# Layer normalizations of the last layer moved from VectorE to ScalarE

**Trace summary.** How to read it: one execution, slowest core, us unless ns; L and a number is a source line. 1 busy time by engine, 2 the same in 40 slices (tenths; PEclk the granted TensorE clock), 3 DMA queues, 4 the chain that set the end, 5 groups by cost and what they waited for, 6 DMA issues and landing times.

```text
span 1087.3 us, 18767 instructions
## 1 busy us (share of the span) xinstructions
PE 857.5 (79%) x6874; PEld 524.2 (48%) x6874; DVE 628.8 (58%) x1956; ACT 459.4 (42%) x796; POOL 346.9 (32%) x461
## 2 busy tenths in 40 slices
PE   4788888978667338989988878982798898999883
PEld 2344444456555125668776764441244444444442
DVE  3554565445276764657576658881655665565642
ACT  2555665833222304534211115662145544554561
POOL 2011113423362652335444433763111212221111
PEclk8888898989787657889798968996589999998996
DMA  9200000012321100000000000002222122212200
GB/s 355 80 2 1 1 2 11 21 52 78 91 65 33 33 1 3 1 2 1 1 1 1 1 1 0 2 0 90 80 74 70 56 69 77 65 57 65 79 14 19
DMA packets 41175, 44.94 MB, mean 41 GB/s; under 512 B 3412, under 2 KB 34260, under 8 KB 40660
## 3 DMA queue, kind: packets, MB, share of 16 engines
q1 hardware_dynamic: 38046, 38.70, 10.9%
q0 software_dynamic: 2048, 4.20, 1.3%
q10 hardware_dynamic: 986, 0.79, 0.2%
HBM read 26.76 MB, written 16.52 MB: 40 GB/s over the span
## 4 chain that ended last, share of the span: by engine, by line
PE 47%; DVE 21%; POOL 13%; issue 7%; ACT 6%; DMA 4%; SPq 2%; POOLq 0%; ACTq 0%; DVEq 0%
PE BANK L2401 3%; PE BANK L216 3%; PE BANK L308 3%; DVE shared L2499 3%; DVE xn L196 2%; PE BANK L2377 2%; PE BANK L2383 2%; PE BANK L2359 2%; PE BANK L1659 2%; DVE arena L382 2%; POOL f_in L923 2%; PE BANK L2365 2%; PE BANK L1052 2%; SPq L2228 2%; PE BANK L1023 2%
## 5 line engine op out<-in xcount | busy, mean ns | idle before, releaser
L2499 DVE TENSOR_REDUCE shared<-BANK 128x6 f32<-128x768 f32 x128 | 121.7, 952 | 100.0 <-PE BANK L2365 99.8
L360 ACT ACTIVATE shared<-BANK 128x1024 f32<-128x1024 f32 x128 | 125.3, 1025 | 89.6 <-PE BANK L291 89.2
L2594 ACT ACTIVATE z_mem<-BANK 128x768 f32<-128x768 f32 x128 | 103.3, 810 | 96.6 <-PE BANK L2383 95.1
L308 PE MATMUL BANK<-shared,arena 128*32 128x256 f32 x1024 | 75.4, 416 | 0.2 <-ACT shared L360 0.2
L2359 PE MATMUL BANK<-W 128*128 128x256 bf16 x256 | 54.7, 299 | 22.3 <-issue 14.9
L291 PE MATMUL BANK<-arena 32*128 32x256 bf16 x512 | 49.5, 288 | 10.1 <-ACT shared L360 7.1
L2685 POOL COPY shared<-shared 128x16 f32<-128x16 f32 x16 | 3.7, 229 | 167.3 <-DVE shared L2499 167.3
L2377 PE MATMUL BANK<-W 128*128 128x256 bf16 x256 | 50.9, 281 | 7.5 <-DVE tmp L2312 6.8
L2401 PE MATMUL BANK<-z_mem,W 128*32 128x256 f32 (+1 forms) x1024 | 51.1, 342 | 1.0 <-ACT z_mem L2594 1.0
L2365 PE MATMUL BANK<-arena 51*128 51x256 bf16 (+1 forms) x512 | 46.9, 265 | 0.0
L891 ACT ACTIVATE arena<-BANK 128x256 f32<-128x256 f32 x46 | 17.7, 384 | 68.8 <-PE BANK L750 68.8
(11 more groups left out here) (325 smaller groups left out, 1974.3 us busy)
## 6 DMA issues: line engine op xcount, KB each, us to landing
z_dramq<-arena SPq DMA_DIRECT2D x16, 192.0 KB, 2.3
z_dramk<-arena SPq DMA_DIRECT2D x16, 192.0 KB, 2.6
arena<-z_dramq SPq DMA_DIRECT2D x32, 96.0 KB
f_in<-f_none SPq DMA_DIRECT2D x2, 1472.0 KB, 23.3
arena<-z_dramk SPq DMA_DIRECT2D x30, 96.0 KB
arena<-f_in SPq DMA_DIRECT2D x10, 256.0 KB, 3.7
f_out<-arena SPq DMA_DIRECT2D x10, 256.0 KB, 2.4
W<-w_dram SPq DMA_DIRECT2D x1, 2291.5 KB, 11.3
```

The lines of the kernel that those rows point to most:

```text
L308: last = pe.matmul(BANK[32 * strip:32 * strip + 32, 4 + p, b * SEQ:(b + 1) * SEQ], a_v[p][:, at:at + WIN], a_w[(2 * m + q) % RING_W][:, r, ...
L360: act.activation(a_w[n % RING_W].rearrange("p r k s -> p (r k s)"), BANK[:, 2 * (n % 2):2 * (n % 2) + 2, :].rearrange("p b s -> p (b s)"), ...
L2499: dve.tensor_reduce(z_mx[S % 2][:, d, :, :], BANK[:, k:k + 2, 0:P + SEQ].rearrange("p r (m c) -> p r m c", m=3), AX.X, ALU.max).then_inc(z ...
L2594: act.activation(z_e[:, n % RING_E, :, :], BANK[:, k:k + 2, 0:P + SEQ], ACT.Exp).then_inc(z_exp, 1)
```

**Starting point.**

- median of 3 runs: 1093.78 us (1091.92 to 1099.84)
- profiled execution, own time: 1089.15 us
- its span: 1087.3 us
- TensorE matmul busy: 857.5 us (79%)
- VectorE busy: 628.8 us (58%)
- ScalarE busy: 459.4 us (42%)
- GpSimd busy: 346.9 us (32%)
- granted TensorE clock, mean: 0.86

**Task.**

```python
x = x + _L3_attn_ref(_layernorm(x, axis=-1), w_in, w_out)
x = x + _L3_ffn_ref(_layernorm(x, axis=-1), weight, aux1, aux2, bias)

def _L3_attn_ref(x, w_in, w_out):          # 16 heads of 8 channels
    q, k, v = to_heads(split(einsum('ble,fe->blf', x, w_in)))
    scores = einsum('bhqd,bhkd->bhqk', q, k) / sqrt(8) + alibi_bias   # causal
    ctx = einsum('bhqk,bhkd->bhqd', softmax(scores), v)
    return ctx @ w_out.T

def _L3_ffn_ref(x, weight, aux1, aux2, bias):
    return tanh(x @ weight @ aux1 @ aux2 + bias)
```

**Change tried.** Six normalizations of the attention (units 2 to 7) and eight of the feed-forward go from VectorE to ScalarE: a tile is written as `Identity(scale * x + bias)` with scale = 1/sqrt(var + eps) and bias = -mean * scale. The bias (`shift`) is made by GpSimd with two more small multiplications for each unit. On each engine's program: VectorE's turns in slots 11 and 14 of 16 go, ahead of that slot's maximum; ScalarE gets them in the same slots, behind that slot's exponential. Two waits of the old form go, and one wait on GpSimd for the normalization two units before (or one, in the feed-forward) comes in.

```diff
-            def z_normal(dve, u):
-                dve.wait_ge(ln_rstd, z_ln(u) + 1)
-                dve.wait_ge(ln_tp, z_ln(u - 2) + 1)
-                dve.wait_ge(z_mid, u - 1)
-                dve.wait_ge(z_lo, u - 1)
+            def z_normal_act(act, u):
+                act.wait_ge(ln_rstd, z_ln(u) + 1)
+                act.wait_ge(ln_tp, z_ln(u - 2) + 1)
+                act.wait_ge(z_lo, u - 1)
                 for t in range(TU):
-                    last = dve.scalar_tensor_tensor(xn[u % 2][:, t, :], X[:, u * TU + t, :], mv[u % 2][:, t, 0:1],
-                                        rstd[u % 2][:, t:t + 1].broadcast_to([P, C]), ALU.subtract, ALU.mult)
+                    last = act.activation(xn[u % 2][:, t, :], X[:, u * TU + t, :], ACT.Identity,
+                                          bias=shift[u % 2][:, t:t + 1], scale=rstd[u % 2][:, t:t + 1])
                 last.then_inc(ln_norm, 1)
+
+            def z_root(pool, u):
+                pool.wait_ge(ln_norm, z_ln(u - 2) + 1)
+                n_root(pool, z_ln(u), u % 2)
...
# VectorE's slots
-                    if s >= 27 and s % 16 == 11:
-                        last_normal((s - 27) // 16)
...
-                    if s % 16 == 14 and 2 <= s // 16 + 3 < UNITS:
-                        z_normal(dve, s // 16 + 3)
...
# ScalarE
+                def last_normal(u):
+                    act.wait_ge(ln_rstd, t_ln(u) + 1)
+                    if u:
+                        act.wait_ge(ln_tp, t_ln(u - 1) + 1)
+                    for t in range(TU):
+                        last = act.activation(t_xn[:, t, :], X[:, u * TU + t, :], ACT.Identity,
+                                              bias=t_shift[:, t:t + 1], scale=t_rstd[:, t:t + 1])
+                    last.then_inc(ln_norm, 1)
...
                     if 0 <= s < SLOTS:
                         exps(s)
+                    if s >= 27 and s % 16 == 11:
+                        last_normal((s - 27) // 16)
+                    if s % 16 == 14 and 2 <= s // 16 + 3 < UNITS:
+                        z_normal_act(act, s // 16 + 3)
...
# GpSimd
-                def rsqrt(n, out, var):
+                def last_root(u):
+                    n = t_ln(u)
                     pool.wait_ge(ln_mom, n + 1)
-                    pool.tensor_tensor(out, var, eps[:, :], ALU.add).then_inc(ln_eps, 1)
+                    if u:
+                        pool.wait_ge(ln_norm, t_ln(u - 1) + 1)
+                    pool.tensor_tensor(t_shift[:, :], t_mv[:, :, 0], minus[:, :], ALU.mult)
+                    pool.tensor_tensor(t_rstd[:, :], t_mv[:, :, 1], eps[:, :], ALU.add).then_inc(ln_eps, 1)
                     pool.wait_ge(ln_eps, n + 1)
-                    pool.tensor_tensor(out, out, half[:, :], ALU.pow).then_inc(ln_rstd, 1)
+                    pool.tensor_tensor(t_rstd[:, :], t_rstd[:, :], half[:, :], ALU.pow).then_inc(ln_pow, 1)
+                    pool.wait_ge(ln_pow, root_at(n))
+                    pool.tensor_tensor(t_shift[:, :], t_shift[:, :], t_rstd[:, :], ALU.mult).then_inc(ln_rstd, 1)
```

More of the change, by code:

```diff
@@ L170, in n_rsqrt, with root_at, n_root @@
             pool.tensor_tensor(rstd[p][:, :], rstd[p][:, :], half[:, :], ALU.pow).then_inc(ln_rstd, 1)
-        def n_root(pool, n):
-            p = n % 2
+        def root_at(n):
+            return n - (UNITS * LAYERS.index("L2_ffn") + 2) + 1
+        def n_root(pool, n, p=None):
+            p = n % 2 if p is None else p
             pool.wait_ge(ln_mom, n + 1)
@@ L178, in n_root @@
             pool.tensor_tensor(rstd[p][:, :], rstd[p][:, :], half[:, :], ALU.pow).then_inc(ln_pow, 1)
-            pool.wait_ge(ln_pow, n - (UNITS * LAYERS.index("L2_ffn") + 2) + 1)
+            pool.wait_ge(ln_pow, root_at(n))
             pool.tensor_tensor(shift[p][:, :], shift[p][:, :], rstd[p][:, :], ALU.mult).then_inc(ln_rstd, 1)
@@ L2150, in build @@
             t_stats, t_mv, t_rstd = sb("t_stats", [P, TU, 6]), sb("t_mv", [P, TU, 2]), sb("t_rstd", [P, TU])
+            t_shift = common([P, TU])
             t_xn, t_xT, t_y = common([P, TU, C]), common([P, UT]), common([P, TU, C])
@@ L2537, in last_stats @@
                     last.then_inc(ln_mom, 1)
[L2539 to L2546, removed]
                 def last_bias(u):
@@ L2701, in z_pool @@
                     if s >= 25 and s % 16 == 9:
-                        rsqrt(t_ln((s - 25) // 16), t_rstd[:, :], t_mv[:, :, 1])
+                        last_root((s - 25) // 16)
                     if s % 16 == 12 and 2 <= s // 16 + 3 < UNITS:
-                        u = s // 16 + 3
-                        rsqrt(z_ln(u), rstd[u % 2][:, :], mv[u % 2][:, :, 1])
+                        z_root(pool, s // 16 + 3)
                     if s >= 33 and s % 16 == 1:
```

**Effect.** Change in run time: +3.6%.

| | before | with the change |
|---|---|---|
| median of 4 runs | 1096.24 us (1091.92 to 1099.84) | 1123.91 us (1116.19 to 1129.27) |
| profiled execution, own time | 1089.15 us | 1116.19 us |
| ratio | | 1.0355, 95% interval 1.0278 to 1.0433 |

What follows compares the result with a forecast made beforehand. It took TensorE, running its program in order, to set the last layer's pace: 16 us lost, 5 us freed and some 2 us given back, net about 9 us slower, so 1103 us, with a range of 1093 to 1114.

Steps and rivals of the forecast that it cites:

- four copies: One normalization on ScalarE in the last layer, four operations behind an exponential: 1.6 us, from the form ScalarE already ran.
- 9.6 us of waits at the context transposes: Slots 11: normalizations ahead of the maxima copy delay the context transposes by 1.6 us in six places, 9.6 us.
- 6 us at the projection: Slots 14: normalizations ahead of the context copy delay the projection in five places, about 1.2 us each, some hidden.
- VectorE's relief: Last layer: fewer VectorE operations free TensorE's waits by some 4 us, plus perhaps 1 us in the pipeline's fill.
- the lead that VectorE and GpSimd win while TensorE stands: Last layer: a stalled TensorE lets VectorE and GpSimd get ahead, giving back some 2 us.
- The last unit's own chain: End of the last layer: the chain of the last unit grows by about half a microsecond.

**Why the prediction missed.**

**The measured cause.** On ScalarE eleven of the fourteen normalizations stand ahead of two copies that TensorE waits for in order, the copy of the maxima in six places (slots 12 of every 16) and the context copy in five (slots 15). TensorE's waits behind them grew from 6.0 to 15.2 us and from 6.4 to 12.1 us, and behind these waits its clock fell more often to 1.2 GHz: from the first exponential of the last layer to the last, TensorE stood 13.9 us longer and was busy 14.7 us longer with the same 2806 matmul instructions. Moved behind the same two copies, the normalizations cost nothing that can be measured: 1093.26 us against 1093.09 before, ratio 1.0045 (0.9989 to 1.0102). Idle operations of the same shape put into the fourteen places of the kernel before, with VectorE's and GpSimd's programs untouched, cost as much as the change: 1125.11 us.

**Right: what stands behind whom.** The prediction took four copies as 1.6 us on ScalarE, from the form that ran there before, and counted 9.6 us of waits at the context transposes and 6 us at the projection. The trace has 1.63 us for four copies, and 9.2 and 5.7 us. The Trainium skill, page "ScalarE: Activation LUTs", section "What ACT_TABLE_LOAD costs", gives fixed parts for an ACTIVATE, 93 ns more for each pointer operand, and an overlap of neighbours; an estimate by it for 128 columns with two such operands is 480 ns for one and 1.64 us for four. The trace agrees: 482 ns and 1.63 us.

**Wrong: what is given back.** It set 5 us for VectorE's relief and 2 us for the lead that VectorE and GpSimd win while TensorE stands. The score matmuls' wait for the maxima fell by 2.2 us, from 2.4 to 0.2, and that is all that the matmuls' waits show of these 7 us. With the idle operations on ScalarE and VectorE's work as it was, it fell to 0.9 us, so most of it came from the lead and not from the relief; and that kernel's 1125.11 us against 1123.91 with the change leave no worth of the relief that can be measured. One place was left out: in the last slots the feed-forward's transposes now wait 1.6 us for ScalarE. The last unit's own chain, behind the last exponential, grew from 23.5 to 24.0 us, the half microsecond that was set for it. By the waits of the matmuls between the first and the last exponential the net is 9.2 + 5.7 + 1.6 - 2.2 = 14.3 us, not 9; TensorE's idle time there grew by 13.9.

**The step that failed most: the clock was left out.** The sum added idle time alone, 9 us net, and put the pace of the matmuls behind the waits at nothing. The slots of the last layer took 28.6 us more, and 14.7 us of this is not idle time but longer busy time of the same matmul instructions, at a mean granted clock of 0.90 in place of 0.95. The test of it is a run: 56 matmuls without use, put into the waits, kept the clock at 1.00 from 820 to 980 us and brought the time from 1123.91 to 1101.41 us, with the ScalarE program unchanged. In its slots the time without a useful matmul stayed (48.9 us against 46.6), while the useful matmuls were busy for 247.6 us in place of 268.9. These 21.3 us are more than the 14.7, as the filling also took away low parts that the kernel before has. With the clock held, 1.2% over the kernel before are left (interval 0.1 to 2.3%), an estimated 13 us; that comparison has lost the low parts on one side only, so its nearness to the waits' 14.3 us, or to the forecast of 9, proves nothing for the sum.

That is how a range of 1093 to 1114 us came to lie under 1123.91: the place and the waits were right, too much was taken as given back, and a second cost of the same waits was missing.

The Trainium skill says in "TensorE: Matmul & The Clock Gate", section "A second HAM failure mode: psum-queue depth-cycling", that frequent micro-idles of TensorE between groups of matmuls can make the clock swing between its two levels. The trace agrees: behind each of the six waits of 2.21 us in slots 12 slow matmuls follow, and the mean granted clock between 940 and 980 us went from 1.00 to 0.87, with TensorE busy for 35 of 40 us both times.

**What to carry to other kernels.**

Before work goes to an engine that looks idle, read which operation comes next in that engine's program and who waits for it; one slot later, behind these operations, the same move cost nothing that could be measured. Busy shares did not decide here: VectorE was busy for 58% of the span, but the score matmuls waited only 2.4 us for its maxima, and its relief bought nothing that could be measured. Where TensorE sets the pace, ask of a new wait what it costs twice, as idle time and as slow matmuls behind it (13.9 and 14.7 us here), and look at the granted clock of the stretch before trusting a sum of waits.

**What the runs showed of the hardware.**

The lower clock followed a wait of 2.2 us in an otherwise busy stretch: TensorE was busy for 5.84 us of the 7 from 919 us on, at a clock of 1.00, then idle for 2.21 us, and from 927 to 933 us it ran at 0.52. All six waits of 2.21 us in the changed kernel's slots 12 were followed by slow matmuls, and so were all six in the kernel with only the feed-forward's normalizations on ScalarE. The changed kernel's waits of 1.08 us in its slots 15, ending at 856.6, 897.3, 938.4 and 981.8 us, were not. A wait of that length is not the only way down: in the kernel before slow matmuls start at 994.55 us, behind a wait of 0.68 us, and why is open.

The slow matmuls did not always begin at the wait's end; behind the wait that ended at 887.43 us the transposes still took 0.63 us, and the first slow ones started at 888.48. And 56 matmuls without use, 15.0 us of TensorE busy time by the profile, made the kernel 22.5 us faster where they stood in waits that were there anyway.
